# The output stage of a graph kernel: two of a pair's four products in single precision, VectorE splits the other two without GpSimd, and G's low part is written at batch 14

## The chip, the cores and the metric

One Trainium2 chip; the kernel runs as one program on its 8 cores, with no exchange between them. Each core gets all 16 batches of x in an order of its own (its own two batches last), does the shared part of the work for all of them, and writes the result for its two. The metric is the device time in microseconds of the slowest core, median over runs.

## The reference

x has 16 batches of 512 nodes with 128 features; adj is 512 x 512. Two layers follow each other, each with a residual and a layer norm:

```
# layer 0
A_hat = D^-1/2 (adj + I) D^-1/2
agg   = A_hat x                                  # per batch
h     = relu(batchnorm(agg W1^T + b1))           # 256 hidden features, statistics over batches x nodes
y     = batchnorm(h W2^T + b2)                   # 128 features, statistics over batches x nodes
x1    = layernorm(x + y)
# layer 1: 8 Euler steps, linear in h
h0    = x1 fc_in_w^T + fc_in_b
h     = h + dt * (alph*0.5*(adj h - h) + h w_eff - h + x1)
out   = layernorm(x1 + h)
```

Both batch norms need the statistics of all 16 batches, so every core computes them all.

## The kernel before, in words

Everything is written by hand, engine by engine: each engine has a list of instructions in a fixed order, and semaphores order the engines against each other. No planner is involved.

**Numbers.** Matmuls are done in one of two forms. A *split* takes both operands as a rounded high part (F32R) and a low part (value minus high part), and sums three fast products: high x high, low x high, high x low (`split_mm`, L967 to L977). The *single-precision* form is one `pe.matmul` on plain F32 tiles; it needs no split operands.

**Stages.** (1) Load and scale the adjacency, split it (Ah_hi, Ah_lo). (2) Aggregation: for b = 0 to 15, `aggregate(b)` and `hidden(b-1)` on TensorE; VectorE scales (`agg_scale`, L729), subtracts the low part (`agg_low`, L733) and takes statistics (L737); ScalarE rounds high parts and stores z into zT; GpSimd makes the low part of x (`x_low`, L344) and, beside it, sums the tables of layer 1 (`g_add`, L366). hidden(15) is done in single precision, two products (L1030). (3) VectorE combines the statistics (bn_aggr, L781, and small operations to L791), which gives bn1_ready. (4) The output stage, where the change lies. (5) bn_aggr and small operations again (L833 to L839), y_T (L841 and L592), transposes, x1, its layer norm. (6) The levels of layer 1, and the output.

**The output stage.** The 16 batches are 8 pairs j = 0 to 7; a pair's two tiles are e = 0 and 1, and each has two halves f = 0 and 1 of the 256 hidden features. So a pair has four (e, f) tiles of 128 x 512. ScalarE applies batch norm and Relu in place to zT (`relu`, L558), two tiles at once for pairs 1 to 6. TensorE computes W2 times h for a tile in `project(j)` (L1098), summing over f into a PSUM bank. Pair j's two banks are shared with pair j-2. VectorE takes the bank's statistics (`o_stats`, L796). In pairs 1 to 6 (SPLIT_PAIRS) the four tiles are done so:

- e = 0, f = 1: single precision with W2_32 (L1118)
- e = 0, f = 0 and e = 1, f = 0: split. VectorE casts both tiles to h_hi in one instruction of 1024 columns (L816) and subtracts both into h_lo in one (L819)
- e = 1, f = 1: split. ScalarE makes h_hi (`h_high`, L562), GpSimd subtracts h_lo (L400)

Pairs 0 and 7 do f = 1 in single precision and f = 0 split for both tiles, one tile at a time. In pair 7 the h_lo of the last tile is GpSimd's (L405).

**What sets the order around it.** TensorE: project(0), a part of the square of P (`p_square`), project(1) to project(7), the rest of `p_square` for tiles 1 and 2, then the transposes of y. project(j) waits for o_read (the statistics of pair j-2), h_ready (the Relus), h_hi0, h_lo0, h_hi1 and h_lo1. ScalarE, from the last batch on: stores of z (L477), at b = 15 the copy G_hi of G_32 (L551, waits for all eight g_add), then Relus and h_high in turn, then copies of the square (L518, L521). VectorE, per pair (L805 to L820): cast h_hi, statistics of (j-2, 1), subtract h_lo, statistics of (j-1, 0). h_hi and h_lo have three slots. GpSimd, behind the last x_low and g_add: wait for the last ag32, copy the f = 1 half of W2 to W2_32 (L395), the six h_lo subtractions of pairs 1 to 6 (L400), G_lo (L403, needs G_hi; read only in stage 6), h_lo of the last tile (L405), the low part of P2's first tile (L410), four ZB products (L416) and a ZB sum (L419).

Lines that the change touches: L118, L394 to L404, L550, L816 to L820 and L1111 to L1120.

Of the kernel before, what the change touches and what calls it, by code (L numbers as in the profile page):

```python
# [17 lines left out]
F32 = mybir.dt.float32  # L18
F32R = mybir.dt.float32r
ALU = mybir.AluOpType  # L20
# [4 lines left out]
P = 128  # L25
# [4 lines left out]
GE = "sem-ge"  # L30
# [12 lines left out]
def gnn_core(nc, x, adj_t, adj, vectors, weights, out):  # L43
    B = x.shape[0]
    D = P
    T = adj.shape[1]
    N = T * P
    FH = weights.shape[1] // D // 2
# [7 lines left out]
    with ExitStack() as ctx:  # L56
# [3 lines left out]
        def at(name, kb, shape, dt=F32):  # L60
            return nc.alloc_sbuf_tensor_at(name, shape, dt, offset=base + int(kb * 1024))


        zT = at("zT", 0, [P, FH, B, N])
# [38 lines left out]
        h_hi = [at(f"h_hi{i}", kb, [P, 3, N], F32R) for i, kb in enumerate((112, 120, 144))]  # L103
        h_lo = [at(f"h_lo{i}", kb, [P, 3, N], F32R) for i, kb in enumerate((128, 136, 152))]
        SLOTS = len(h_hi)
# [9 lines left out]
        X_own = at("X_own", 180, [P, OWN, N])  # L115
        dinv_row = at("dinv_row", 184, [P, N])

        W2_32 = at("W2_32", 184, [P, D])  # L118

# [33 lines left out]
        w2_raw = raw[:, D + H:].rearrange("p (f o) -> p f o", f=FH)  # L155
# [25 lines left out]
        def sem(name):  # L181
# [32 lines left out]
        X_hi_ready, X0_split, X1_split, X_split, agg_done, ag32_ready, ag_hi_ready, agg_split = (sem(n) for n in (  # L214
            "X_hi_ready", "X0_split", "X1_split", "X_split", "agg_done", "ag32_ready", "ag_hi_ready", "agg_split"))
# [3 lines left out]
        W2_32_ready, h_ready, h_hi0, h_lo0, h_lo0_last, h_hi1, h_lo1, o_done, o_read = (sem(n) for n in (  # L219
            "W2_32_ready", "h_ready", "h_hi0", "h_lo0", "h_lo0_last", "h_hi1", "h_lo1", "o_done", "o_read"))  # L220
# [28 lines left out]
        def o_bank(j, e):  # L249
            return wide[3 - j % 2][:, e]  # L250
# [22 lines left out]
        def relu_count(j, f, to):  # L273

            before = 0 if j == 0 else 2 * j + 2
            return before + f + 1 + (FH * (to - 1) if j in (0, PAIRS - 1) else 0)


        SPLIT_PAIRS = range(1, PAIRS - 1)
# [41 lines left out]
        def _(pool):  # L321
# [69 lines left out]
                        pool.wait_ge(F_evac, STEPS + 1)  # L391
                    g_add(m)

            pool.wait_ge(ag32_ready, B)  # L394
            pool.tensor_scalar(W2_32[:], w2_raw[:, 1], 1.0, 1.0, ALU.mult, ALU.mult).then_inc(W2_32_ready, 1)  # L395
            for n, j in enumerate(SPLIT_PAIRS):
                if j >= SLOTS:

                    pool.wait_ge(o_done, 2 * (j - SLOTS + 1))
                pool.tensor_tensor(h_lo[j % SLOTS][:, 2], zT[:, 1, 2 * j + 1], h_hi[j % SLOTS][:, 2].bitcast(F32),  # L400
                                   ALU.subtract).wait_op(h_hi1, n + 1, GE).then_inc(h_lo1, 1)

            pool.tensor_tensor(G_lo[:], G_32[:], G_hi[:].bitcast(F32), ALU.subtract).wait_op(  # L403
                G_hi_ready, 1, GE).then_inc(G_ready, 1)  # L404
            pool.tensor_tensor(h_lo[(PAIRS - 1) % SLOTS][:, 1], zT[:, 0, B - 1],  # L405
                               h_hi[(PAIRS - 1) % SLOTS][:, 1].bitcast(F32), ALU.subtract).wait_op(
                                   h_hi0, PAIRS + 2, GE).then_inc(h_lo0_last, 1)
# [32 lines left out]
        def _(act):  # L440
# [88 lines left out]
            for b in range(B):  # L529
                if b < B - 1:  # L530
                    agg_high(b)
                if b >= 1:
                    for f in range(FH):
                        z_store(b - 1, f)
                if b + 2 < B:
                    x_high(b + 2)
                if F_FROM <= b < F_FROM + 6:
                    f_store(b - F_FROM)
                if b in (1, 2):
                    if b == 1:  # L540
                        act.wait_ge(c_ready, 1)
                        act.wait_ge(adj_in, 16)
                    pn_scale(range(2 * b - 2, 2 * b))
                if b == PN_FROM:
                    p_high()
                if b == PT_FROM:
                    pt_high()
                if b in G_SHARES:
                    g_scale(G_SHARES[b])
                if b == B - 1:  # L550
                    act.activation(G_hi[:], G_32[:], ACT.Copy).wait_op(g_added, STEPS, GE).then_inc(G_hi_ready, 1)  # L551

            z_store(B - 1, 0)
# [86 lines left out]
            for t in range(T):  # L640
                act.activation(rs_y[:, 0, t], mv_y[:, t, :, 1], ACT.Sqrt, bias=eps).wait_op(
                    y_mom, t + 1, GE).then_inc(y_sd, 1)
                if t:

                    for b in range(OWN if t < T - 1 else OWN - 1):
                        last = y_normalize(t - 1, b)
# [3 lines left out]
        def _(dve):  # L650
# [9 lines left out]
            n = linked(dve.tensor_scalar(d_cl, vec[:, DV:DV + 1], 0.0, 1.0, ALU.max, ALU.min).wait_op(vec_in, 16, GE))  # L660
# [4 lines left out]
            n = linked(dve.tensor_copy(c_n_hi, c_n).wait_op(dve_link, c_link, GE))  # L665
# [29 lines left out]
            n = linked(dve.reduce_sum(rs, bank[4].rearrange("p (u q) -> p u q", u=T), AX.X).wait_op(A_tr, 1, GE))  # L695
# [109 lines left out]
            for j in range(1, PAIRS):  # L805

                if j == SLOTS - 1:

                    dve.wait_ge(PT_ready, T)
                if j >= SLOTS:  # L810

                    dve.wait_ge(o_done, 2 * (j - SLOTS + 1))
                z, hi, lo = zT[:, 0, 2 * j:2 * j + 2, :], h_hi[j % SLOTS][:, 0:2], h_lo[j % SLOTS][:, 0:2]
                if j == PAIRS - 1:
                    break
                dve.tensor_copy(hi, z).wait_op(h_ready, relu_count(j, 0, 2), GE).then_inc(h_hi0, 1)  # L816
                if j >= 2:
                    o_stats(j - 2, 1)
                dve.tensor_tensor(lo, z, hi.bitcast(F32), ALU.subtract).wait_op(h_hi0, j + 2, GE).then_inc(h_lo0, 1)  # L819
                o_stats(j - 1, 0)  # L820

            dve.tensor_copy(hi[:, 0], z[:, 0]).wait_op(h_ready, relu_count(PAIRS - 1, 0, 1), GE).then_inc(h_hi0, 1)
# [143 lines left out]
        def _(pe):  # L966
# [131 lines left out]
            def project(j):  # L1098
                if j == 1:

                    pe.wait_ge(z_stored, FH * B)
                if j >= 2:

                    pe.wait_ge(o_read, 2 * (j - 1))
                for e in range(2):

                    singly = j in (0, PAIRS - 1)
                    n0 = j + 2 if not singly else (0 if j == 0 else PAIRS) + e + 1
                    lo0 = (h_lo0_last, 1) if j == PAIRS - 1 and e else (h_lo0, n0)
                    first_half = (o_bank(j, e), W2_hi[:, 0], W2_lo[:, 0], h_hi[j % SLOTS][:, e], h_lo[j % SLOTS][:, e])  # L1110
                    if e and j in SPLIT_PAIRS:  # L1111
                        n1 = j - SPLIT_PAIRS[0] + 1
                        split_mm(*first_half, True, False, hi=(h_hi0, n0), lo=lo0, late="m")
                        last = split_mm(o_bank(j, e), W2_hi[:, 1], W2_lo[:, 1], h_hi[j % SLOTS][:, 2],
                                        h_lo[j % SLOTS][:, 2], False, True, hi=(h_hi1, n1), lo=(h_lo1, n1), late="m")
                    else:

                        pe.matmul(o_bank(j, e), W2_32[:], zT[:, 1, 2 * j + e], start=True, stop=False).wait_op(  # L1118
                            h_ready, relu_count(j, 1, e + 1 if singly else 2), GE)
                        last = split_mm(*first_half, False, True, hi=(h_hi0, n0), lo=lo0, late="m")  # L1120
                    last.then_inc(o_done, 1)
# [173 lines left out]
```

## Time and profile before

| | |
|---|---|
| median of 3 runs | 186.37 us (185.45 to 186.4) |
| the profiled execution, its own time | 186.66 us |
| its span, slowest core (core 5) | 184.9 us |
| spans of the 8 cores | 181.5 to 184.9 us |
| granted TensorE clock, mean of each core | 0.993 to 1.000 |
| TensorE busy / weight load | 166.3 us (90%) / 135.1 us (73%) |
| VectorE / ScalarE / GpSimd busy | 131.1 (71%) / 105.5 (57%) / 85.7 us (46%) |

The profile shows one execution on its slowest core. Times in it count from the first instruction (the span); the device time has 1.8 us more around it. PE is TensorE's matmul, PEld its weight load, DVE VectorE, ACT ScalarE, POOL GpSimd. A matmul's recorded duration includes its way through the array, so matmuls in a row overlap in the records: the pace is read from one start to another. A single-precision matmul is recorded as two. `h_hi1` or `zT` with buffer numbers are shown without them.

### The profile page before, as it was taken

The page shows a single profiled execution, that of the slowest core. Times are in us where ns is not written, and L with a number is a line of the kernel's source. Part 1 is how long each engine was busy: PE and PEld are TensorE (multiplying, and loading weights), DVE is VectorE, ACT ScalarE, POOL GpSimd, SP SyncE. Part 2 cuts the span into 40 slices and gives each one's busy share as a digit, 9 for nine tenths or more (in the row PEclk, how much of TensorE's full clock was granted, in tenths as well). Part 3 has the DMA queues.
Part 4 walks back from the last instruction along what each step waited for, and adds up shares of the span by engine and source line. Part 5 has one row for each costly group of instructions (what it writes and reads, how often), then busy time and mean ns, then how long its engine had stood idle before and what let it go on. Part 6 is the DMA issues. An engine that isn't in the chain of part 4 may idle for free.

```text
span 184.9 us, 2546 instructions; the slowest of 8 cores (181.5 to 184.9 us)
## 1 busy us (share of the span) xinstructions
PE 166.3 (90%) x831; PEld 135.1 (73%) x831; DVE 131.1 (71%) x265; ACT 105.5 (57%) x228; POOL 85.7 (46%) x93
## 2 busy tenths in 40 slices
PE   4598997979999999999999989879798999999990
PEld 3467885857878888888666655457668999999980
DVE  0569268699958768776877999997897922424674
ACT  2577139517798887877389999900666311111323
POOL 3050126982689998878000564829489200000001
PEclk9999999999999999999999999999999999999999
DMA  4995021210122500000000000000000000000003
GB/s 78 305 344 154 0 59 44 75 57 0 57 57 60 159 12 2 2 0 4 0 0 0 0 0 0 2 4 0 0 0 0 4 0 0 4 0 0 0 4 113
DMA packets 3900, 7.38 MB, mean 40 GB/s; under 512 B 432, under 2 KB 1072, under 8 KB 3760
## 3 DMA queue, kind: packets, MB, share of 16 engines
q1 hardware_dynamic: 3888, 7.22, 13.4%
q8 instruction: 7, 0.11, 0.3%
q14 instruction: 5, 0.04, 0.1%
HBM read 6.69 MB, written 0.52 MB: 39 GB/s over the span
## 4 chain that ended last, share of the span: by engine, by line
PE 56%; DVE 21%; ACT 8%; issue 7%; POOL 3%; DMA 3%; SPq 0%; DVEq 0%; ACTq 0%; POOLq 0%
PE banks L974 51%; DVE h_lo L819 4%; ACT zT L560 3%; DMA vec<-vectors 3%; DVE h_hi L816 2%; DVE st L797 2%; DVE x L869 2%; PE banks L1118 2%; POOL X_lo L344 1%; POOL R_lo L332 1%; ACT sum_junk L454 1%; PE banks L1030 1%; ACT X_hi L449 1%; DVE st_y L951 1%; DVE x_lo L876 1%
## 5 line engine op out<-in xcount | busy, mean ns | idle before, releaser
L974 PE MATMUL banks<-Ah_hi,X_hi 128*128 128x512 f32 x64 | 26.3, 410 | 0.0
L974 PE MATMUL banks<-Ah_hi,X_lo 128*128 128x512 f32 x64 | 25.9, 405 | 0.0
L974 PE MATMUL banks<-Ah_lo,X_hi 128*128 128x512 f32 x64 | 25.9, 404 | 0.0
L344 POOL TENSOR_TENSOR X_lo<-X_ring,X_hi 128x512 fp32r<-128x512 f32 x12 | 15.7, 1306 | 17.2 <-ACT X_hi L449 17.2
L470 ACT ACTIVATE ag_hi<-ag 128x512 fp32r<-128x512 f32 x15 | 9.5, 634 | 18.7 <-DVE ag L729 18.7
L560 ACT ACTIVATE zT<-zT,small 128x1024 f32<-128x1024 f32 (+1 forms) x20 | 19.9, 1058 | 0.4 <-DVE small L791 0.4
L729 DVE TENSOR_TENSOR ag<-banks,dinv_row 128x512 f32<-128x512 f32 x16 | 11.0, 686 | 12.4 <-PE banks L974 9.4
L626 ACT ACTIVATE V_hi<-V 128x256 fp32r<-128x256 f32 x16 | 6.4, 419 | 22.6 <-DVE V L920 22.6
L477 ACT ACTIVATE zT<-banks 128x512 f32<-128x512 f32 x32 | 17.4, 591 | 3.3 <-DVE st L753 3.2
L737 DVE BATCH_NORM_STATS2 st<-zT 128x6 f32<-128x512 f32 x28 | 19.0, 681 | 0.0
L733 DVE TENSOR_TENSOR ag_lo<-ag,ag_hi 128x512 fp32r<-128x512 f32 x15 | 15.0, 1000 | 5.3 <-ACT ag_hi L470 4.3
L974 PE MATMUL banks<-V_hi,P_hi 128*128 128x256 f32 x64 | 18.1, 283 | 0.0
L974 PE MATMUL banks<-V_hi,P_lo 128*128 128x256 f32 x64 | 18.1, 283 | 0.0
L974 PE MATMUL banks<-V_lo,P_hi 128*128 128x256 f32 x64 | 18.1, 283 | 0.0
L436 POOL TENSOR_SCALAR y_out<-y_out,mv_y,rs_y 128x128 f32<-128x128 f32 x1 | 0.8, 786 | 36.5 <-DVE rs_y L953 36.5
L400 POOL TENSOR_TENSOR h_lo<-zT,h_hi 128x512 fp32r<-128x512 f32 x6 | 9.7, 1622 | 16.9 <-ACT h_hi L564 15.3
L920 DVE TENSOR_TENSOR V<-banks,ZB 128x256 f32<-128x256 f32 x12 | 4.9, 425 | 13.8 <-PE banks L974 13.8
L974 PEld LDWEIGHTS banks<-Ah_lo,X_hi 128*128 128x128 f32 x64 | 12.6, 197 | 2.9
L974 PEld LDWEIGHTS banks<-Ah_hi,X_hi 128*128 128x128 f32 x64 | 12.6, 197 | 2.8 <-POOL X_lo L344 0.3
L974 PEld LDWEIGHTS banks<-Ah_hi,X_lo 128*128 128x128 f32 x64 | 12.6, 197 | 2.4
L366 POOL TENSOR_TENSOR G<-G,g_tmp 128x384 f32<-128x384 f32 (+3 forms) x15 | 13.2, 895 | 0.3
L974 PE MATMUL banks<-h_hi,W_hi 128*128 128x512 f32 x22 | 12.7, 575 | 0.0
(204 smaller groups left out, 475.8 us busy)
## 6 DMA issues: line engine op xcount, KB each, us to landing
X_ring<-x SPq DMA_DIRECT2D x14, 256.0 KB, 2.9
A_T<-adj_t SPq DMA_DIRECT2D x4, 256.0 KB, 5.2
A_n<-adj SPq DMA_DIRECT2D x1, 1024.0 KB, 10.0
X_own<-x SPq DMA_DIRECT2D x2, 256.0 KB, 3.4
out<-y_out SPq DMA_DIRECT2D x4, 128.0 KB, 1.8
raw<-weights SPq DMA_DIRECT2D x1, 320.0 KB, 6.4
vec<-vectors SPq DMA_DIRECT2D x1, 73.5 KB, 5.1
```

What stands on the lines that cost most here:

```text
L344: pool.tensor_tensor(X_lo[:, b % 2], x_tile(b), X_hi[:, b % 2].bitcast(F32), ALU.subtract).wait_op(X_hi_ready, b + 1, GE).then_inc(X_split, 1)
L366: added = pool.tensor_tensor(G_32[:, slots], G_32[:, slots], g_tmp[:, m % 2, slots], ALU.add)
L400: pool.tensor_tensor(h_lo[j % SLOTS][:, 2], zT[:, 1, 2 * j + 1], h_hi[j % SLOTS][:, 2].bitcast(F32), ALU.subtract).wait_op(h_hi1, n + 1, G ...
L470: act.activation(ag_hi[:, b % 2], ag_32[:, b % 2], ACT.Copy).wait_op(ag32_ready, b + 1, GE).then_inc(ag_hi_ready, 1)
L477: act.activation(zT[:, f, b], z_bank(b, f), ACT.Copy).wait_op(z_done, FH * b + f + 1, GE).then_inc(z_stored, 1)
L560: act.activation(z, z, ACT.Relu, bias=t1[:, f:f + 1], scale=s1[:, f:f + 1]).then_inc(h_ready, 1)
L626: act.activation(V_hi[:, i % 2, t], V_32[:, t], ACT.Copy).wait_op(V_sum, T * i + t + 1, GE).then_inc(V_hi_ready, 1)
L729: dve.tensor_tensor(ag_32[:, b % 2], bank[b % 2], dinv_row[:], ALU.mult).wait_op(agg_done, b + 1, GE).then_inc(ag32_ready, 1)
L733: dve.tensor_tensor(ag_lo[:, b % 2], ag_32[:, b % 2], ag_hi[:, b % 2].bitcast(F32), ALU.subtract).wait_op(ag_hi_ready, b + 1, GE).then_inc ...
L737: return dve.bn_stats(st1[:, f, b], zT[:, f, b]).wait_op(z_stored, FH * b + f + 1, GE)
L819: dve.tensor_tensor(lo, z, hi.bitcast(F32), ALU.subtract).wait_op(h_hi0, j + 2, GE).then_inc(h_lo0, 1)
L974: done = pe.matmul(dst, w, m, start=begin, stop=end, skip_group_check=shared)
```

## The change

Pairs 1 to 6 are divided anew. Both halves of e = 0 are single-precision products, so W2_32 now holds both halves of W2 (256 columns instead of 128). Both halves of e = 1 are split. VectorE casts one tile (512 columns) and subtracts two (512 columns each); the second of them is the one that GpSimd did, and waits for ScalarE's h_high. GpSimd has no work left in the pairs. The copy G_hi moves on ScalarE from batch 15 to batch 14, and G_lo moves on GpSimd from behind the six subtractions to the place ahead of the W2_32 copy. Pairs 0 and 7 are as before.

```diff
-        W2_32 = at("W2_32", 184, [P, D])
+        W2_32 = at("W2_32", 184, [P, FH, D])
...
-            pool.wait_ge(ag32_ready, B)
-            pool.tensor_scalar(W2_32[:], w2_raw[:, 1], 1.0, 1.0, ALU.mult, ALU.mult).then_inc(W2_32_ready, 1)
-            for n, j in enumerate(SPLIT_PAIRS):
-                if j >= SLOTS:
-
-                    pool.wait_ge(o_done, 2 * (j - SLOTS + 1))
-                pool.tensor_tensor(h_lo[j % SLOTS][:, 2], zT[:, 1, 2 * j + 1], h_hi[j % SLOTS][:, 2].bitcast(F32),
-                                   ALU.subtract).wait_op(h_hi1, n + 1, GE).then_inc(h_lo1, 1)
-
             pool.tensor_tensor(G_lo[:], G_32[:], G_hi[:].bitcast(F32), ALU.subtract).wait_op(
                 G_hi_ready, 1, GE).then_inc(G_ready, 1)
+            pool.wait_ge(ag32_ready, B)
+            pool.tensor_scalar(W2_32[:], w2_raw, 1.0, 1.0, ALU.mult, ALU.mult).then_inc(W2_32_ready, 1)
...
-                if b == B - 1:
+                if b == B - 2:
                     act.activation(G_hi[:], G_32[:], ACT.Copy).wait_op(g_added, STEPS, GE).then_inc(G_hi_ready, 1)
...
-                dve.tensor_copy(hi, z).wait_op(h_ready, relu_count(j, 0, 2), GE).then_inc(h_hi0, 1)
+                dve.tensor_copy(hi[:, 1], z[:, 1]).wait_op(h_ready, relu_count(j, 0, 2), GE).then_inc(h_hi0, 1)
                 if j >= 2:
                     o_stats(j - 2, 1)
-                dve.tensor_tensor(lo, z, hi.bitcast(F32), ALU.subtract).wait_op(h_hi0, j + 2, GE).then_inc(h_lo0, 1)
+                dve.tensor_tensor(lo[:, 1], z[:, 1], hi[:, 1].bitcast(F32), ALU.subtract).wait_op(
+                    h_hi0, j + 2, GE).then_inc(h_lo0, 1)
+                dve.tensor_tensor(h_lo[j % SLOTS][:, 2], zT[:, 1, 2 * j + 1], h_hi[j % SLOTS][:, 2].bitcast(F32),
+                                  ALU.subtract).wait_op(h_hi1, j - SPLIT_PAIRS[0] + 1, GE).then_inc(h_lo1, 1)
                 o_stats(j - 1, 0)
...
-                    if e and j in SPLIT_PAIRS:
+                    if j in SPLIT_PAIRS and e == 0:
+
+                        for f in range(FH):
+                            last = pe.matmul(o_bank(j, e), W2_32[:, f], zT[:, f, 2 * j], start=f == 0,
+                                             stop=f == FH - 1).wait_op(h_ready, relu_count(j, f, 2), GE)
+                    elif j in SPLIT_PAIRS:
                         n1 = j - SPLIT_PAIRS[0] + 1
                         split_mm(*first_half, True, False, hi=(h_hi0, n0), lo=lo0, late="m")
                         last = split_mm(o_bank(j, e), W2_hi[:, 1], W2_lo[:, 1], h_hi[j % SLOTS][:, 2],
                                         h_lo[j % SLOTS][:, 2], False, True, hi=(h_hi1, n1), lo=(h_lo1, n1), late="m")
                     else:
 
-                        pe.matmul(o_bank(j, e), W2_32[:], zT[:, 1, 2 * j + e], start=True, stop=False).wait_op(
+                        pe.matmul(o_bank(j, e), W2_32[:, 1], zT[:, 1, 2 * j + e], start=True, stop=False).wait_op(
                             h_ready, relu_count(j, 1, e + 1 if singly else 2), GE)
```

## Rows read from the trace of the kernel before

**Rows 1.** The page, busy time, share of the span and instructions of each engine.
```profile
PE 166.3 (90%) x831; PEld 135.1 (73%) x831; DVE 131.1 (71%) x265; ACT 105.5 (57%) x228; POOL 85.7 (46%) x93
```
**Rows 2.** Chain of waits from 96 to 131: shares by line; start, length, what.
```profile
by line: DVE h_lo L819 22.4%; ACT zT L560 18.4%; PE banks L974 15.4%; DVE h_hi L816 10.8%; DVE st L797 9.6%; PE banks L1118 8.0%; issue 7.0%; DVE small L835 3.5%; DVE y_T L841 2.3%; DVE small L833 1.7%; PE banks L1133 0.9%; DVE small L834 0
...
127.86 0.17 DVE small L834
...
128.05 1.23 DVE small L835
...
129.91 0.82 DVE y_T L841
```
**Rows 3.** Busy time by stretch; columns PE, PEld, DVE, ACT, POOL, then clock, DMA.
```profile
41.00:90.60 49.60, 48.56 (x216) 40.34 (x217) 38.43 (x53) 37.16 (x105) 37.89 (x35) 1.00 0.12 35
...
100.88:126.30 25.42, 22.64 (x77) 13.60 (x76) 24.45 (x29) 18.68 (x22) 15.09 (x9) 1.00 0.00 1
...
142.10:176.70 34.60, 34.59 (x279) 34.11 (x280) 15.33 (x37) 7.64 (x18) 2.46 (x5) 1.00 0.00 1
```
**Rows 4.** Timeline of GpSimd: start, length, line, operation, idle time before.
```profile
104.29 1.80 POOL L400 TENSOR_TENSOR h_lo<-zT,h_hi 128x512 fp32r<-128x512 f32 x1 [1.64 <-ACT h_hi L564]
...
117.27 3.08 POOL L403 TENSOR_TENSOR G_lo<-G,G_hi 128x1152 fp32r<-128x1152 f32 x1
...
127.97 1.29 POOL L419 TENSOR_TENSOR ZB<-ZB,g_row 128x512 f32<-128x512 f32 x1
```
**Rows 5.** Timeline of VectorE, and the group of its subtractions in the pairs.
```profile
99.51 0.69 DVE L816 CAST h_hi<-zT 128x1024 fp32r<-128x1024 f32 x1 [0.69 <-ACT zT L560]
...
105.46 1.18 DVE L816 CAST h_hi<-zT 128x1024 fp32r<-128x1024 f32 x1
...
118.39 3.04 DVE L819 TENSOR_TENSOR h_lo<-zT,h_hi 128x1024 fp32r<-128x1024 f32 x1
...
122.90 0.67 DVE L824 TENSOR_TENSOR h_lo<-zT,h_hi 128x512 fp32r<-128x512 f32 x1
123.49 0.41 DVE L826 CAST h_hi<-zT 128x512 fp32r<-128x512 f32 x1
...
L819 DVE TENSOR_TENSOR h_lo<-zT,h_hi 128x1024 fp32r<-128x1024 f32 x6 | 10.3, 1712 | 0.0
```
**Rows 6.** Timeline of TensorE's matmuls at both ends of project(1) to project(7).
```profile
90.64 1.88 PE L1030 MATMUL banks<-ag,raw 128*128 128x512 f32 x4
...
92.59 0.40 PE L974 MATMUL banks<-PT_lo,Pn_hi 128*128 128x512 f32 x1
...
96.98 1.12 PE L1118 MATMUL banks<-zT,W 128*128 128x512 f32 x2 [0.33 <-ACT zT L560]
...
100.88 1.02 PE L1118 MATMUL banks<-zT,W 128*128 128x512 f32 x2
...
123.20 1.02 PE L1118 MATMUL banks<-zT,W 128*128 128x512 f32 x2
...
126.31 0.40 PE L974 MATMUL banks<-PT_hi,Pn_hi 128*128 128x512 f32 x1
```
**Rows 7.** Timeline of ScalarE: the Relus of pair 2 and of pair 7.
```profile
101.18 2.36 ACT L560 ACTIVATE zT<-zT,small 128x1024 f32<-128x1024 f32 x2
...
115.84 2.92 ACT L560 ACTIVATE zT<-zT,small 128x512 f32<-128x512 f32 x4
```
**Rows 8.** Batches 14 and 15 on GpSimd and ScalarE; VectorE's groups there (page).
```profile
85.64 1.48 POOL L366 TENSOR_TENSOR G<-G,g_tmp 128x128 f32<-128x128 f32 x3
...
90.96 1.28 ACT L477 ACTIVATE zT<-banks 128x512 f32<-128x512 f32 x2 [3.22 <-DVE st L753]
92.13 1.16 ACT L551 ACTIVATE G_hi<-G 128x1152 fp32r<-128x1152 f32 x1
...
L729 DVE TENSOR_TENSOR ag<-banks,dinv_row 128x512 f32<-128x512 f32 x16 | 11.0, 686 | 12.4 <-PE banks L974 9.4
L737 DVE BATCH_NORM_STATS2 st<-zT 128x6 f32<-128x512 f32 x28 | 19.0, 681 | 0.0
```

## The prediction

> **What bounds the kernel now.** I read the page first. All five engines are busy in most slices and TensorE is busy 90% of the span [rows 1], so a share names no bound; a stage has to be looked at. Next came the chain of waits, for the stretch in which the change lies. From project(0) on, the chain leaves TensorE and runs over VectorE's h_hi casts and h_lo subtractions, and at the end over the statistics, the small operations behind bn_aggr, and y_T [rows 2]. Then the busy time of that stretch: from 100.88 (first product of project(1)) to 126.31 (the product behind project(7)) are 25.4 us, of which VectorE is busy 24.5, TensorE by its records 22.6 and ScalarE 18.7 [rows 3, 6]. VectorE sets the pace here.
>
> Then why. The timelines of GpSimd and VectorE, side by side, show a pattern [rows 4, 5]. GpSimd's subtraction at 104.29 ends at 106.09; VectorE's cast, started at 105.46, ends at 106.64, 0.55 us later, and takes 1.18 us where the same cast takes 0.69 with GpSimd idle. G_lo on GpSimd runs from 117.27 to 120.35; the h_lo subtraction that VectorE starts at 118.39 ends at 121.43, 1.08 us later, after 3.04 us. So these two kinds of VectorE work make no progress while GpSimd runs, and then need about their usual time. The pairs 1 to 6 lose some 4.8 us of VectorE's time so. Of their twelve casts and subtractions six are stretched, three of each, by 0.5 to 1.84 us. For the subtractions it can be read from their group: 6 take 10.3 us, where six at twice 0.6 (122.90 to 123.49 is one of half the size) would take 7.2, so 3.1 us; the three casts lose 1.7 (one cast and one subtraction stand in the rows for their kind). The small operation at 128.05 takes 1.22 us in the same way, behind the ZB sum that GpSimd starts at 127.97 [rows 2, 4]; the one ahead of it, begun before the sum, took 0.17.
>
> The Trainium skill, "SBUF — State Buffer", section "SBUF: two separate sides", calls the port pair of VectorE and GpSimd an exclusive lock that whoever starts first keeps for a whole instruction. The ends above agree with it. If the ports were shared by halves instead, the small operation of 0.16 us would hardly be held up and the sum below would be 4.7 rather than 4.35 us.
>
> **The change, part by part.**
>
> *TensorE's work.* Call a single-precision product of 512 columns F, and one of the three products of a split S. The nearest rows to the new pair of bare products are those of hidden(15): two F start at 90.64, one S follows, and the next S starts at 92.59: 2F + S = 1.95. project(7), two tiles of F + 3S, takes 123.20 to 126.31: 2F + 6S = 3.11 [rows 6]. That gives F = 0.86 and S = 0.23. A changed pair is e=0 with 2F and e=1 with 6S: again 2F + 6S, 3.11 us. It was F + 9S = 2.94. So TensorE gets 6 x 0.17 = 1.0 us more work. Its path from 100.88 is seven pairs of 3.11 = 21.8 us if it never waits, against 25.43 before: project(7) ends at 122.65, **3.66 us earlier**. Since two bare products in a row have a row of their own, no price is unknown there; what could still lengthen them is a wait, and that is the next two parts' question.
>
> *ScalarE.* Its Relus and h_high are not touched. Pair 2 starts at 101.18 and pair 7 at 115.84: 2.93 us a pair [rows 7], less than 3.11, so TensorE falls behind it and does not wait. The slimmest point is project(1): its second product needs Relu(1,1), which is done some 0.5 us ahead of 101.18 since h_high(1) lies between, and TensorE arrives at 100.88, with that product 0.86 later.
>
> *VectorE.* A pair loses half the cast and half the first subtraction and gains the subtraction that GpSimd did: one cast (0.41), two subtractions (0.67), two statistics (0.69), 3.13 us by records. Records overlap by 0.08 (122.90 to 123.49 is 0.59) [rows 5], five times: 2.7 us. The new wait is for h_hi1, and behind it stand the statistics of (j-1, 0) and the cast of j+1. Pair 4 as an example: Relu(4,0) is done near 108.2, the cast runs from 108.4, the statistics of (2,1) end near 109.4, and project(4) asks for them at 110.2. The first subtraction ends at 110.0; h_high(4) ends at 110.1, so the wait costs 0.1; the second subtraction ends at 110.75, and TensorE reads it at 113.1. The slimmest such margin is 0.5 us (project(2) and the statistics of (0,1)). VectorE is hidden behind TensorE in all seven pairs, with some 0.4 us a pair to spare.
>
> *GpSimd.* Its six subtractions go, and with them every GpSimd instruction from 97 to 119 us. That removes the 4.8 us of stretching.
>
> *G_hi and G_lo.* The last G sum ends at 87.12; ScalarE copies G_hi (1.16 us) to about 88.9 and is idle until 90.96, so nothing waits for it. SP and the DMA queues are not touched: the change moves no transfer, and no wait of SP is on a semaphore that moves. The old place, 92.13, was hidden too (VectorE's bn_aggr sets the next step): gain nil. G_lo then runs from 88.9 to 92.0, and the W2_32 copy, now 256 columns and queued behind it, at G_lo's rate (3.08 for 1152) needs 0.7 us; TensorE wants it at 96.98 [rows 4, 6, 8]. Beside G_lo VectorE has statistics and the ag scaling. These two kinds averaged 681 and 686 ns in all their executions, most of them made while GpSimd was busy 37.9 of 49.6 us [rows 3, 8], so G_lo stretches nothing there. If that cover were gone, up to 3.1 us of G_lo would fall on the path; on the other side there is nothing to gain. I take nil, the value of the nearest rows.
>
> *The end of the stage.* The statistics of the last tile and bn_aggr follow TensorE: the first small operation behind them started at 127.86, 1.55 us behind 126.31 [rows 2, 6], and could start at 124.20. GpSimd's queue is paced by VectorE's cast of the last tile: cast at 123.49, ZB sum from 127.97 to 129.26, that is 4.48 and 5.77 us later [rows 4, 5]. After the change I put that cast at 118.75: h_high(6) done 115.95, then subtraction 116.6, statistics 117.2, cast 117.55, statistics 118.15, subtraction 118.75. The ZB sum is then at 123.2 to 124.5 and holds the small operation by 0.35, where it held one by 1.06. So y_T, 129.91 before [rows 2], starts at 125.56: **4.35 us earlier**. TensorE, with 15 products behind project(7) (3.4 us), is done at 126.1 and y_T at 126.4, so TensorE doesn't bound it. Bounds: no block at all, 3.66 + 1.06 = 4.72; a full block, as now, 3.66.
>
> *Behind it.* GpSimd's later work starts when ScalarE has stored P2, and that follows y_T, so the two engines meet as before and the rest of the kernel moves up whole.
>
> **Sum.** The profiled execution took 186.66 us with a span of 184.9; it becomes 182.3 with a span of 180.5. The median of the runs shown is 186.37, 0.3 below the profiled one: 182.0.
>
> **The rivals.**
> *No block at the end.* If the last cast comes 0.4 us sooner, the ZB sum is over in time and 4.72 us are gained: 181.65. The cast's place is the least sure of my numbers.
> *VectorE still paces.* If its records don't overlap around the new wait (3.13) and the wait for h_high costs 0.3 rather than 0.1, a pair takes 3.4 us. That is 0.3 x 6 = 1.8 more, 0.35 of it inside the block: 2.9 us gained, 183.5. For it: VectorE has an in-order queue, and ScalarE's 2.93 a pair is close. Against it: 0.4 us a pair to spare.
> *The stretch is VectorE's own (slower).* If GpSimd isn't the cause of the 4.8 us, but something that goes on, such as reading h_hi and zT beside ScalarE and TensorE, then TensorE's waits stay, and it has 1.0 us more work: 187.4. It decides from the point where five sixths of the stretch remain. Against it: all six stretched operations end 0.55 (casts) or 1.08 us (subtractions) after GpSimd's end, and those that start and end with no GpSimd work beside them are never long. It is also the case in which the change doesn't do what it says.
> *The gain is spent by several small waits*, so that nothing is seen. I have no row for it.
>
> The clock speaks for no rival: the granted clock reads 1.00 (the 2.4 GHz level) in this stretch and in one where TensorE was busy 34.59 of 34.60 us [rows 3].
>
> **How the numbers follow.** Forecast 0.65 (own range 181.6 to 182.7), no block 0.12, VectorE still paces 0.17: faster by over 0.5% 0.94. Gain spent 0.03, the same. Stretch stays 0.03, slower. 0.5% (0.9 us) is about what a measurement of this kernel can tell from no change. The three runs spread over 0.95 us, so a median may be off by some 0.4; from no block less that, 181.2, to VectorE still paces plus some of it, 183.8.
>
> **What would show it.** Right: project(1) to the product behind project(7) in 21.8 us, with no wait of TensorE for VectorE; casts of 0.41 and subtractions of 0.67 us in pairs 1 to 6, none longer; no GpSimd work from about 93 to 119; GpSimd's G_lo of 3.1 us near 89, with statistics still 0.68 beside it; the two bare products 1.72 us; a small operation behind bn_aggr of about 0.5 us. Wrong: a pair period over 3.2 us, and then who TensorE waits for (statistics: VectorE paces; h_ready: ScalarE); long casts without GpSimd (the stretch is VectorE's own); project(0) starting on the W2_32 copy rather than on its Relu (G_lo in the way).

## The result and the profile after

The changed kernel takes 181.16 us in the median of four runs (180.59 to 182.47), the kernel before 186.28 (four runs, with those shown above). The ratio is 0.9726, 95% interval 0.9685 to 0.9768. The forecast was 182.0 with a range from 181.2, so the result lies just outside the range: the direction and TensorE's new pace came out, and the gain is 5.1 us in this measurement where 4.35 were forecast. The unaltered kernel, measured again beside other kernels, gave 181.94 us against 186.14 and a ratio of 0.9767 (0.9713 to 0.982). So the two questions are where the 0.7 us between the measurements lie, and what carries the gain.

The profiled execution took 181.4 us, with a span of 179.7 on its slowest core. Its timeline of TensorE, at the starts of project(1), project(2), project(7) and of the product behind it:

```profile
99.69 1.88 PE L1110 MATMUL banks<-zT,W 128*128 128x512 f32 x4
...
102.80 1.88 PE L1110 MATMUL banks<-zT,W 128*128 128x512 f32 x4
...
118.30 1.02 PE L1119 MATMUL banks<-zT,W 128*128 128x512 f32 x2
...
121.40 0.40 PE L970 MATMUL banks<-PT_hi,Pn_hi 128*128 128x512 f32 x1
```

TensorE's waits from 96 to 127 us are one line (us in total, times, longest):

```profile
PE banks L1119 <- ACT zT L553: 0.3, 1, 0.3
```

These answer to [rows 6]. The two bare products in a row are recorded as four matmuls. A pair takes 3.11 us from one start to the next, the seven take 21.71 (21.77 was forecast, 25.43 before), and TensorE waits only once, at the start of project(0), as before. The chain of waits says the same: it lies on TensorE from project(0) to the end of the stage. Where the kernel before had VectorE's casts and subtractions in it [rows 2], there is now this (start, length, what):

```profile
115.36 1.72 PE banks L1110 x4
117.07 1.38 PE banks L970 x6
118.46 0.86 PE banks L1119 x2
119.32 0.69 PE banks L970 x3
120.01 0.86 PE banks L1119 x2
120.87 0.71 PE banks L970 x3
...
121.60 0.71 DVE st L790
...
122.95 0.39 DVE small L830
...
124.16 0.82 DVE y_T L837
```

A single-precision product is 0.86 us, two are 1.72, a half in split form is 0.69, as the prediction had worked out. VectorE in the same pairs, and GpSimd (timelines):

```profile
104.28 0.41 DVE L809 CAST h_hi<-zT 128x512 fp32r<-128x512 f32 x1
...
105.21 0.68 DVE L812 TENSOR_TENSOR h_lo<-zT,h_hi 128x512 fp32r<-128x512 f32 x1
106.00 0.69 DVE L814 TENSOR_TENSOR h_lo<-zT,h_hi 128x512 fp32r<-128x512 f32 x1
...
117.55 0.42 DVE L822 CAST h_hi<-zT 128x512 fp32r<-128x512 f32 x1
...
122.95 0.38 DVE L830 TENSOR_TENSOR small<-small,vec 128x1 f32<-128x1 f32 x1
...
128.48 1.53 DVE L865 TENSOR_SCALAR x<-xy,mv_x,rs_x 128x128 f32<-128x128 f32 x4
...
134.25 2.56 DVE L865 TENSOR_SCALAR x<-xy,mv_x,rs_x 128x128 f32<-128x128 f32 x4
```

```profile
87.67 2.67 POOL L394 TENSOR_TENSOR G_lo<-G,G_hi 128x1152 fp32r<-128x1152 f32 x1 [1.74 <-ACT G_hi L544]
90.29 0.42 POOL L397 TENSOR_SCALAR W<-raw 128x256 f32<-128x256 f32 x1
118.06 1.27 POOL L398 TENSOR_TENSOR h_lo<-zT,h_hi 128x512 fp32r<-128x512 f32 x1 [27.34 <-DVE h_hi L822]
...
122.03 1.29 POOL L412 TENSOR_TENSOR ZB<-ZB,g_row 128x512 f32<-128x512 f32 x1
```

No cast or subtraction of the pairs is stretched, against [rows 5]. GpSimd works on G_lo at 87.67, is done with W2_32 at 90.71, and then idle for 27.3 us. Its ZB sum starts 4.48 us behind VectorE's cast at 117.55, as before, and now holds a small operation for 0.22 us (0.38 instead of 0.16) where it held one for 1.06.

**Every core, by stretches.** The numbers above are one core's. The next table gives the mean over the eight cores of each profile, with each stretch worked out from starts on each core's own timelines: the stage (first product of project(1) to the product behind project(7)), from there to y_T, from y_T to the transposes of the second x1, and the whole way from the last small operation behind the first bn_aggr (bn1) to the end of the span. Labels are those of the experiments below; the median of each kernel's runs and the ratio to the kernel before stand beside them. The ratio is to the kernel before as measured beside each (medians 186.14 us for e1 to e4, 186.66 for e5 to e7, 186.00 for e8 and e9). One execution each of e1, e5 and e9 (197.49, 187.75 and 180.62 us), and of the kernel before in each of the last two sets, fell in a slower state: it counts in the median and not in the ratio, and without it the medians are 181.80, 184.94 and 178.89 us, and 186.27 and 185.93 for the kernel before.

| kernel | stage | to y_T | y_T to x1 | bn1 to end | median | ratio (95%) |
|---|---|---|---|---|---|---|
| before | 25.43 | 3.59 | 12.44 | 90.17 | 186.28 | |
| after | 21.71 | 2.72 | 12.61 | 85.76 | 181.16 | 0.9726 (0.9685 to 0.9768) |
| e1, after again | 21.71 | 2.73 | 12.58 | 85.75 | 181.94 | 0.9767 (0.9713 to 0.982) |
| e2, G's part back | 21.73 | 2.65 | 12.39 | 86.14 | 183.48 | 0.9865 (0.9812 to 0.9919) |
| e3, G's part alone | 23.86 | 3.52 | 12.57 | 88.65 | 184.01 | 0.9894 (0.9856 to 0.9933) |
| e4, GpSimd keeps its six | 21.70 | 2.72 | 12.53 | 85.67 | 181.42 | 0.9728 (0.9667 to 0.979) |
| e5, VectorE takes all three | 23.72 | 3.62 | 12.70 | 88.77 | 184.96 | 0.9922 (0.9884 to 0.9959) |
| e7, three tiles of four | 22.71 | 2.54 | 12.65 | 86.61 | 182.72 | 0.98 (0.9754 to 0.9846) |
| e8, the tiles alone | 21.84 | 3.80 | 12.58 | 86.99 | 182.61 | 0.9836 (0.9794 to 0.9877) |
| e6, GpSimd put off | 21.71 | 2.54 | 10.64 | 83.62 | 179.12 | 0.9635 (0.9569 to 0.9701) |
| e9, the same again | 21.71 | 2.54 | 10.64 | 83.59 | 179.20 | 0.9655 (0.9601 to 0.9709) |

From bn1 to the end the change is worth 4.41 us (90.17 to 85.76): 3.72 in the stage, 0.87 from it to y_T, and 0.17 lost in the layer norm behind it.

### The profile page after: what moved, and what is told of

It reads as the page before. It is cut to its first block, busy times and chain, and to the rows that moved or that the text cites. A ratio compares the mean times of both kernels' runs of the same rounds, so it can differ in the third digit from the quotient of the medians.

```text
span 179.7 us, 2530 instructions; the slowest of 8 cores (176.8 to 179.7 us)
## 1 busy us (share of the span) xinstructions
PE 163.5 (91%) x825; PEld 133.2 (74%) x825; DVE 124.1 (69%) x271; ACT 106.0 (59%) x228; POOL 75.9 (42%) x87
## 4 chain that ended last, share of the span: by engine, by line
PE 68%; DVE 11%; issue 9%; POOL 5%; ACT 5%; DVEq 0%; POOLq 0%; ACTq 0%
PE banks L970 55%; PE banks L1110 6%; PE banks L1119 2%; POOL R_lo L332 2%; POOL X_lo L344 1%; DVE x L865 1%; PE banks L1000 1%; PE banks L1026 1%; ACT x_hi L597 1%; DVE st_y L947 1%; DVE x_lo L872 1%; DVE st_x L849 1%; ACT zT L553 1%; DVE ag L722 1%; POOL A_T L348 1%
## 5 line engine op out<-in xcount | busy, mean ns | idle before, releaser
L970 PE MATMUL banks<-Ah_hi,X_hi 128*128 128x512 f32 x64 | 25.6, 400 | 0.0
L970 PE MATMUL banks<-Ah_hi,X_lo 128*128 128x512 f32 x64 | 25.0, 391 | 0.0
L970 PE MATMUL banks<-Ah_lo,X_hi 128*128 128x512 f32 x64 | 25.0, 390 | 0.0
L726 DVE TENSOR_TENSOR ag_lo<-ag,ag_hi 128x512 fp32r<-128x512 f32 x15 | 14.1, 943 | 5.4 <-ACT ag_hi L463 4.3
L970 PEld LDWEIGHTS banks<-Ah_lo,X_hi 128*128 128x128 f32 x64 | 12.1, 189 | 2.7
L970 PEld LDWEIGHTS banks<-Ah_hi,X_hi 128*128 128x128 f32 x64 | 12.2, 190 | 2.6 <-POOL X_lo L344 0.3
L366 POOL TENSOR_TENSOR G<-G,g_tmp 128x384 f32<-128x384 f32 (+3 forms) x15 | 13.7, 939 | 0.3
L970 PEld LDWEIGHTS banks<-Ah_hi,X_lo 128*128 128x128 f32 x64 | 12.2, 190 | 2.3
L398 POOL TENSOR_TENSOR h_lo<-zT,h_hi 128x512 fp32r<-128x512 f32 x1 | 1.3, 1269 | 27.3 <-DVE h_hi L822 27.3
L970 PEld LDWEIGHTS banks<-V_hi,P_hi 128*128 128x128 f32 x64 | 12.3, 192 | 0.0
```

What stands on the lines that cost most here:

```text
L366: added = pool.tensor_tensor(G_32[:, slots], G_32[:, slots], g_tmp[:, m % 2, slots], ALU.add)
L726: dve.tensor_tensor(ag_lo[:, b % 2], ag_32[:, b % 2], ag_hi[:, b % 2].bitcast(F32), ALU.subtract).wait_op(ag_hi_ready, b + 1, GE).then_inc ...
L970: done = pe.matmul(dst, w, m, start=begin, stop=end, skip_group_check=shared)
```

## The experiments

The causes in question: T, TensorE's pace and the lock between VectorE and GpSimd, as predicted; against it, that VectorE's stretch is its own; and, once the result was there, that the change makes something early faster.

**e1.** The changed kernel, without an edit.

> The changed kernel once more, unaltered. From bn1_ready (the last small operation behind the first bn_aggr) to the end of the span all eight cores of the two profiles differ by 4.4 us in the mean (90.18 against 85.76), but the medians differ by 5.1. Theory 'start': the missing 0.7 us is the spread of when the first batch is ready (18.0 to 22.1 us on 16 cores of two profiles), which the change does not touch. Then more runs bring the gain towards 4.4 us: a ratio near 0.976 (0.972 to 0.979), and the first ag scaling lies at 18 to 22 us, with no lead in all cores. Rival 'early stages': the change makes something before batch 14 faster. Then the ratio stays at 0.9726 or below and the first ag scaling leads by about 1 us again. Output stage from the first product of project(1) to the product behind project(7): 21.7 us in either.

Measured: ratio 0.9767. The first ag scaling starts at 18.5 to 21.6 us on its eight cores, at 18.0 to 20.9 in the first profile of this kernel and at 18.4 to 22.1 in that of the kernel before. From there to bn1 each of these 24 cores needs 72.8 to 73.0 us. So nothing from the first scaling to bn1 got faster; when the first batch is ready varies by over 3 us from core to core, and the metric takes the slowest core. The ratio alone does not decide, as its interval holds 0.9726 too. The spans of all eight cores say more: in these runs they average 182.95 us over 17 executions of the kernel before and 178.49 over six of the changed one, 4.46 us apart and close to the 4.41 of the table. Theory "start" holds.

**e2.** G's part undone.

```diff
-            pool.tensor_tensor(G_lo[:], G_32[:], G_hi[:].bitcast(F32), ALU.subtract).wait_op(
-                G_hi_ready, 1, GE).then_inc(G_ready, 1)
             pool.wait_ge(ag32_ready, B)
             pool.tensor_scalar(W2_32[:], w2_raw, 1.0, 1.0, ALU.mult, ALU.mult).then_inc(W2_32_ready, 1)
+            pool.tensor_tensor(G_lo[:], G_32[:], G_hi[:].bitcast(F32), ALU.subtract).wait_op(
+                G_hi_ready, 1, GE).then_inc(G_ready, 1)
...
-                if b == B - 2:
+                if b == B - 1:
                     act.activation(G_hi[:], G_32[:], ACT.Copy).wait_op(g_added, STEPS, GE).then_inc(G_hi_ready, 1)
```

> The changed kernel with G's part undone: G_hi at batch 15 again, and on GpSimd first the W2_32 copy, then G_lo. Theory 'lock': G_lo (2.7 us) starts when G_hi is done, some 0.9 us ahead of the first small operation with two SBUF inputs behind bn_aggr, and holds it until it ends: that operation takes 1.5 to 2.0 us instead of 0.16, and project(0) starts 1.5 to 2.0 us later. Time 1.5 to 2.0 us above the changed kernel; output stage 21.7 as there. Rival 'no lock, VectorE's stretch is its own': the small operations take 0.16, the time is that of the changed kernel within 0.3 us.

Measured: ratio 0.9865, 1.5 us above e1 by the medians. Timelines of VectorE, GpSimd and TensorE on the slowest core:

```profile
93.07 1.83 DVE L778 TENSOR_TENSOR small<-small,vec 128x2 f32<-128x2 f32 x1
...
92.21 2.67 POOL L396 TENSOR_TENSOR G_lo<-G,G_hi 128x1152 fp32r<-128x1152 f32 x1 [2.62 <-ACT G_hi L544]
...
97.49 1.12 PE L1119 MATMUL banks<-zT,W 128*128 128x512 f32 x2 [2.00 <-ACT zT L553]
```

Its busy time in a stretch of project(0) (PE, PEld, DVE, ACT, POOL, then the granted clock):

```profile
99.50:102.20 2.70, 2.70 (x6) 1.46 (x5) 1.51 (x3) 2.67 (x4) 0.00 (x0) 0.50 0.00 0
```

G_lo ends at 94.88 and the small operation, 0.16 us long elsewhere, at 94.90. That settles what a stretch is: VectorE's operation on two elements per partition can't be slow by itself, it waits for GpSimd's end. The price came out: 1.67 us more for that operation, and TensorE waits 2.00 instead of 0.34 ahead of project(0), on all eight cores. (It lies ahead of bn1, so the table's column from bn1 on doesn't hold it.) On three cores something else is added, see the last section.

**e3.** The kernel before with G's part alone.

```diff
+            pool.tensor_tensor(G_lo[:], G_32[:], G_hi[:].bitcast(F32), ALU.subtract).wait_op(
+                G_hi_ready, 1, GE).then_inc(G_ready, 1)
             pool.wait_ge(ag32_ready, B)
             pool.tensor_scalar(W2_32[:], w2_raw[:, 1], 1.0, 1.0, ALU.mult, ALU.mult).then_inc(W2_32_ready, 1)
...
-            pool.tensor_tensor(G_lo[:], G_32[:], G_hi[:].bitcast(F32), ALU.subtract).wait_op(
-                G_hi_ready, 1, GE).then_inc(G_ready, 1)
...
-                if b == B - 1:
+                if b == B - 2:
                     act.activation(G_hi[:], G_32[:], ACT.Copy).wait_op(g_added, STEPS, GE).then_inc(G_hi_ready, 1)
```

> The kernel before with G's part alone (G_hi at batch 14, G_lo ahead of the W2_32 copy); pairs as before. Theory 'lock': the subtraction of pair 6 falls from 3.04 to 1.2 us, the other stretched ones (casts of pairs 3, 4, 6, subtractions of 4 and 5) stay; output stage 23.9 us (23.6 to 24.3) instead of 25.4, time 1.5 to 2.0 us below the kernel before. Rival 'the stretch is VectorE's own': the subtraction stays near 3 us and the time that of the kernel before.

Measured: stage 23.86 us, ratio 0.9894. On the slowest core the subtraction of pair 6 is down from 3.04 to 1.20, and the cast of pair 6 still takes 1.38 instead of 0.69, ending 0.55 us behind GpSimd's subtraction. From bn1 to the end the kernel gains 1.52 us, by the medians 2.1, where 1.5 to 2.0 were expected. Timeline of VectorE, then of GpSimd:

```profile
114.61 1.38 DVE L816 CAST h_hi<-zT 128x1024 fp32r<-128x1024 f32 x1
...
116.52 1.20 DVE L819 TENSOR_TENSOR h_lo<-zT,h_hi 128x1024 fp32r<-128x1024 f32 x1
```

```profile
114.14 1.30 POOL L402 TENSOR_TENSOR h_lo<-zT,h_hi 128x512 fp32r<-128x512 f32 x1 [1.15 <-ACT h_hi L564]
```

**e4.** The changed kernel, but GpSimd keeps its six subtractions.

```diff
+            for n, j in enumerate(SPLIT_PAIRS):
+                if j >= SLOTS:
+                    pool.wait_ge(o_done, 2 * (j - SLOTS + 1))
+                pool.tensor_tensor(h_lo[j % SLOTS][:, 2], zT[:, 1, 2 * j + 1], h_hi[j % SLOTS][:, 2].bitcast(F32),
+                                   ALU.subtract).wait_op(h_hi1, n + 1, GE).then_inc(h_lo1, 1)
...
-                dve.tensor_tensor(h_lo[j % SLOTS][:, 2], zT[:, 1, 2 * j + 1], h_hi[j % SLOTS][:, 2].bitcast(F32),
-                                  ALU.subtract).wait_op(h_hi1, j - SPLIT_PAIRS[0] + 1, GE).then_inc(h_lo1, 1)
```

> The changed kernel, but the low part of (e 1, f 1) stays on GpSimd in pairs 1 to 6. VectorE then has 2.1 us a pair plus what the lock adds (at most 1.3, the length of GpSimd's subtraction): 3.4 at most, in the mean less than 3.1. Theory 'TensorE paces once VectorE's own load is down': stage 21.7 to 22.2 us, time within 0.5 us of the changed kernel; so the split of the tiles, not GpSimd's absence, carries most of the gain. Rival 'GpSimd's absence carries it': casts and subtractions are stretched as before and the stage takes 23 us or more, time over 1.3 us above the changed kernel.

Measured: stage 21.70 us, from bn1 to the end 85.67, the changed kernel's times. One GpSimd subtraction, and VectorE's two groups in the stage on the same core (count, busy, mean ns, idle before):

```profile
109.32 1.27 POOL L402 TENSOR_TENSOR h_lo<-zT,h_hi 128x512 fp32r<-128x512 f32 x1 [1.66 <-ACT h_hi L564]
```

```profile
L819 DVE TENSOR_TENSOR h_lo<-zT,h_hi 128x512 fp32r<-128x512 f32 x5 | 3.3, 667 | 0.0
L816 DVE CAST h_hi<-zT 128x512 fp32r<-128x512 f32 x5 | 2.4, 472 | 3.8 <-ACT zT L560 3.8
```

GpSimd works in every pair, and nothing is stretched by more than 0.06 us but one cast of pair 7 (0.90). VectorE is done with a pair early and idle until the next Relu (3.8 us before five casts); GpSimd starts on h_high, when VectorE has its cast and subtraction behind it. So the step "GpSimd's subtractions go, and that removes the stretching" was not what made the gain: with VectorE's share of the split halved, GpSimd may stay.

**e5.** The products of the kernel before, all three low parts on VectorE, G's part as changed.

```diff
-            for n, j in enumerate(SPLIT_PAIRS):
...
                 dve.tensor_tensor(lo, z, hi.bitcast(F32), ALU.subtract).wait_op(h_hi0, j + 2, GE).then_inc(h_lo0, 1)
+                dve.tensor_tensor(h_lo[j % SLOTS][:, 2], zT[:, 1, 2 * j + 1], h_hi[j % SLOTS][:, 2].bitcast(F32),
+                                  ALU.subtract).wait_op(h_hi1, j - SPLIT_PAIRS[0] + 1, GE).then_inc(h_lo1, 1)
```

> The products of the kernel before (one tile of four in single precision), G's part as changed, and VectorE does all three low parts of pairs 1 to 6; GpSimd has no work there. VectorE has a cast of 1024 (0.61), a subtraction of 1024 (1.15), one of 512 (0.6) and two statistics (1.22): 3.6 us a pair, against TensorE's 2.94. Theory 'load': VectorE paces at 3.6 a pair, stage 24.5 to 25.5 us, none of its operations stretched, time 0 to 1.5 us below the kernel before. Rival 'GpSimd's absence carries the gain': stage under 23 us, time within 1.5 us of the changed kernel.

Measured: stage 23.72, ratio 0.9922: below the expected 24.5 to 25.5. A pair on the slowest core's VectorE (timeline), from one cast to the next 3.53 us, none of it stretched:

```profile
105.82 0.68 DVE L809 CAST h_hi<-zT 128x1024 fp32r<-128x1024 f32 x1
...
107.02 1.21 DVE L812 TENSOR_TENSOR h_lo<-zT,h_hi 128x1024 fp32r<-128x1024 f32 x1
108.14 0.69 DVE L813 TENSOR_TENSOR h_lo<-zT,h_hi 128x512 fp32r<-128x512 f32 x1
...
109.35 0.68 DVE L809 CAST h_hi<-zT 128x1024 fp32r<-128x1024 f32 x1
```

The pace was right (3.6 expected), but it rules only the five steps from the cast of pair 2 to that of pair 7 (102.29 to 119.95), not six as I had reckoned; the first step, from the cast of pair 1, takes 3.09. What follows stands: with GpSimd out of the pairs the old division gains 0.14 us in the stage over e3 (23.86 to 23.72), and from bn1 to the end nothing (88.65 and 88.77). What VectorE no longer waits it has to work.

**e7.** Three of four tiles in single precision.

```diff
-                        split_mm(*first_half, True, False, hi=(h_hi0, n0), lo=lo0, late="m")
-                        last = split_mm(o_bank(j, e), W2_hi[:, 1], W2_lo[:, 1], h_hi[j % SLOTS][:, 2],
-                                        h_lo[j % SLOTS][:, 2], False, True, hi=(h_hi1, n1), lo=(h_lo1, n1), late="m")
+                        pe.matmul(o_bank(j, e), W2_32[:, 1], zT[:, 1, 2 * j + 1], start=True, stop=False)
+                        last = split_mm(*first_half, False, True, hi=(h_hi0, n0), lo=lo0, late="m")
...
-                if j in SPLIT_PAIRS:
-                    h_high(j)
...
-                dve.tensor_tensor(h_lo[j % SLOTS][:, 2], zT[:, 1, 2 * j + 1], h_hi[j % SLOTS][:, 2].bitcast(F32),
-                                  ALU.subtract).wait_op(h_hi1, j - SPLIT_PAIRS[0] + 1, GE).then_inc(h_lo1, 1)
```

> The changed kernel with three of a pair's four tiles in single precision in pairs 1 to 6: (e 1, f 1) too, so no h_high on ScalarE and no second subtraction on VectorE. TensorE has 3F + 3S = 3.27 us a pair instead of 3.11. Theory 'TensorE paces the changed stage': stage 21.7 + 0.96 = 22.7 us, time 0.8 to 1.1 us above the changed kernel though ScalarE and VectorE have less to do. Rival 'VectorE or ScalarE still paces': stage at or below 21.7 us, time the same or lower.

Measured: stage 22.71 us, one more than the changed kernel, and 86.61 from bn1 to the end, 0.85 more (the medians differ by 0.8 against e1, from another set of runs). TensorE paces the changed stage.

**e8.** The new division of the tiles alone. The edit is that of e4 without G's part.

> The kernel before with only the division of the tiles changed (e 0 in single precision, e 1 split): GpSimd keeps its six subtractions, and G_hi and G_lo stay in their old places, so G_lo (2.7 to 3.1 us) comes right behind GpSimd's sixth subtraction, while VectorE has the casts and subtraction of pair 7. With G moved the same division gave a stage of 21.7 us. Theory 'lock': G_lo holds VectorE's cast of (7,0) for up to 2.3 us; the statistics of (5,1) behind it are late, and project(7) waits for them: stage 22.5 to 23.5 us, time 0.8 to 2 us above the changed kernel. Rival 'VectorE's spare time swallows G_lo': stage 21.7 to 22.0 us, time within 0.5 us of the changed kernel, and G's move would be worth nothing beside the new division.

Measured: stage 21.84 us, so the rival was right for the stage and theory "lock" wrong there: VectorE's spare time swallows G_lo. It was right about the price, 1.3 us from bn1 to the end (86.99, against 85.67 of e4, from which only G's part differs), but for another place (timelines of VectorE and GpSimd on the slowest core):

```profile
117.04 2.54 DVE L825 TENSOR_TENSOR h_lo<-zT,h_hi 128x512 fp32r<-128x512 f32 x1
119.50 0.41 DVE L827 CAST h_hi<-zT 128x512 fp32r<-128x512 f32 x1
...
124.01 1.27 DVE L839 TENSOR_TENSOR small<-small,vec 128x1 f32<-128x1 f32 x1
```

```profile
116.19 2.85 POOL L403 TENSOR_TENSOR G_lo<-G,G_hi 128x1152 fp32r<-128x1152 f32 x1
119.99 1.27 POOL L405 TENSOR_TENSOR h_lo<-zT,h_hi 128x512 fp32r<-128x512 f32 x1 [0.96 <-DVE h_hi L827]
...
123.98 1.28 POOL L419 TENSOR_TENSOR ZB<-ZB,g_row 128x512 f32<-128x512 f32 x1
```

G_lo holds a subtraction of pair 7, that makes the last cast late (119.50), the cast starts GpSimd's queue, and its ZB sum then falls wholly on one of the small operations behind bn_aggr. The stretch from the stage to y_T is 3.80 us instead of 2.72.

**e6 and e9.** GpSimd's work behind the stage put off.

```diff
             pool.wait_ge(o_done, 2 * (PAIRS - 2))
-            level_bias(3)
-            p2_low(1)
-            p2_low(2)
-            level_bias(2)
-            p2_low(3)
-            for i in (1, 0):
-                level_bias(i)
+            pool.wait_ge(x1_ready[1], 1)
+            for u in (1, 2, 3):
+                p2_low(u)
+            for i in (3, 2, 1, 0):
+                level_bias(i)
```

> The changed kernel with GpSimd's work behind the output stage put off: P2's low parts of tiles 1 to 3 and all ZB sums wait for x1_ready of the second batch. Theory 'lock, behind the stage too': the first small operation behind the second bn_aggr takes 0.16 instead of 0.38, and from y_T to the transposes of the second x1 the chain takes 10 us or less instead of 12.2 to 12.8, as the normalizations (1.5 and 2.6 us for four) and the x_lo subtraction (1.3) are no longer stretched. Time 2 to 3.3 us below the changed kernel. Rival 'given back': GpSimd's 14.7 us of work then collide with the x_lo and V_lo subtractions or make TensorE wait for P2_ready, and half or more of it is lost again.

> The kernel with GpSimd's later work put off, once more, for a narrower interval. From bn1_ready to the end it takes 83.6 us where the changed kernel takes 85.8 and the kernel before 90.2, so the ratio to the kernel before should be near 0.965, and the difference to the changed kernel 2.1 us.

Measured: 179.12 and 179.20 us, ratios 0.9635 and 0.9655, 2.1 us from bn1 to the end below the changed kernel. Timeline of VectorE on the slowest core of e6:

```profile
122.79 0.16 DVE L828 TENSOR_TENSOR small<-small,vec 128x1 f32<-128x1 f32 x1
...
132.25 1.11 DVE L863 TENSOR_SCALAR x<-xy,mv_x,rs_x 128x128 f32<-128x128 f32 x4
...
136.29 1.62 DVE L870 TENSOR_TENSOR x_lo<-x,x_hi 128x256 fp32r<-128x256 f32 x2
```

From y_T to the second x1 it takes 10.64 us on every core, where 10 or less were expected and 12.2 to 12.8 were there, and each group of four normalizations takes 1.11 us instead of 1.5 and 2.6. Later collisions exist (the x_lo pair at 136.29) and cost nothing: the stretch behind x1 is unchanged, 42.8 us.

## Why the prediction was right or wrong, point by point

**The bound and the stretch.** Right. The six stretched operations were waits for GpSimd, shown by e2 (0.16 to 1.83 us, ending with G_lo) and e3 (3.04 to 1.20). The Trainium skill, "SBUF — State Buffer", section "SBUF: two separate sides", calls the port pair of the two engines an exclusive lock; in e2 the stretched operation ends 0.02 us behind G_lo, as that rule has it.

**TensorE's sum.** Right: 3.11 us a pair, stage 21.71 for 21.77, no wait. e7 shows that it paces: one more single-precision product for a split of three costs 0.17 a pair. The single-precision product at 0.86 against 0.23 for one of a split is 3.7 times as long; the Trainium skill, "FP8 and Floating Point Precision", section "TensorE Precision Notes", has true FP32 go through the array in four passes, which fits.

**"That removes the 4.8 us of stretching."** The stretching went, but its cause was given wrongly: GpSimd's six subtractions need not go for it. The prediction took three edits as one sum. Alone, G's move brings 1.57 us of the stage, the new division 3.59 (25.43 to 21.84), and both together 3.72; taking GpSimd out of the pairs brings 0.14 with the old division and nothing with the new one. Nearly all of the gain is VectorE's halved share of the split: VectorE is then through with a pair's cast and subtraction before GpSimd starts (e4), and where the two still meet, its spare time covers it in the stage (e8). G's move is worth 1.3 us beside the new division, 1.1 of it at the end of the stage (3.80 to 2.72 us to y_T), where the prediction had no term for it.

**VectorE and the new wait.** The last cast came 17.86 us behind the first product of project(1), 17.87 were forecast. The time to spare was less than the 0.4 us a pair of the prediction: the pairs' casts follow each other at 2.94 us, ScalarE's pace, and TensorE's pairs at 3.11, so 0.17. The wait for h_hi1 never reached TensorE, and e4 shows that this wait bought nothing.

**G_hi and G_lo at batch 14.** Right that it is hidden; W2_32 is ready at 90.71, 5.1 us before its first use.

**The end of the stage.** The term was mis-sized: a block of 0.22 us instead of 0.35, so y_T comes 3.72 + 0.87 = 4.59 us earlier, not 4.35. No block at all would give 0.18 more (e6 and e7: 2.54 to y_T).

**"The rest of the kernel moves up whole."** Wrong by 0.17 us in the mean, within what a core meets by chance: in both kernels the cores take from 12.2 to 12.8 us from y_T to x1, as their two groups of normalizations take 1.3 to 1.5 and 2.2 to 2.6 us beside GpSimd's products. Together, 4.41 us for 4.35.

**From the sum to the median, and the range.** This is the step that failed. The sum took the 4.35 us over to the median of the slowest core and put what lies ahead of bn1 at nothing; the range let a median be off by some 0.4 us, from the spread of three runs of one kernel, and put the low end at 181.2. The measured gain holds both kernels' scatter of the first batch's arrival on the slowest of eight cores: in the two profiles bn1 of the slowest core is at 94.97 and 93.77, 1.2 us apart, with no part of the change in it, and the other 4.0 us of the 5.2 between the two spans lie behind it. The same kernel then gave a median of 181.94, inside the range. What makes the first batch's arrival vary is open. The rivals "VectorE still paces" and "the stretch is VectorE's own" were not seen; "no block" was too far by 0.18.

## What to carry to other kernels

Where VectorE and GpSimd hold each other up, look first at whether VectorE has time to spare: with its load down, GpSimd's work could stay, and without that, taking GpSimd's work over gained next to nothing (0.14 us). GpSimd's work costs where it meets VectorE operations that everything behind them waits for, even when it is far from them in the code; here two such places were worth 1.1 and 2.1 us. And a change of several edits should be priced edit by edit as well as in sum, and the slowest core's start belongs in the range.

## What the hardware did that I had not expected

In e2 TensorE stood idle for 2.0 us ahead of project(0) instead of 0.34. On three of the eight cores its granted clock then fell: on the slowest, the line shown for e2 reads 0.50 from 99.50 to 102.20, the 1.2 GHz level, where it was 1.00 ahead of the pause. On these three, bn1 to project(1) took 7.5 us for 5.9 on the others, so the pause cost 1.6 us a second time. The other five cores made the same pause and lost nothing. In e8 TensorE waited 1.2 us for y_T and no core lost anything. The waiting goes both ways. In the kernel before, a GpSimd subtraction that takes 1.27 us elsewhere takes 2.30 when VectorE's subtraction began 0.06 us ahead of it, and ends 1.16 us behind that one's end (timelines of VectorE and GpSimd):

```profile
107.16 1.20 DVE L819 TENSOR_TENSOR h_lo<-zT,h_hi 128x1024 fp32r<-128x1024 f32 x1
```

```profile
107.22 2.30 POOL L400 TENSOR_TENSOR h_lo<-zT,h_hi 128x512 fp32r<-128x512 f32 x1 [1.13 <-ACT h_hi L564]
```

It then held VectorE's cast of the next pair (108.90 to 110.08, 1.18 us), so there each engine's wait made the other's. G_lo too took 3.08 us in the kernel before and 2.85 in e8, where a VectorE cast that had waited for GpSimd was still running at its start, and 2.65 to 2.67 in all other profiles.
